# Transposes threaded one by one between the matmuls of all three stages, with the projection's evictions in two parts and the split of the FFN weights moved

**Profiler page.** The page is one execution under the profiler, slowest core; times in us unless marked ns, Lnnn a source line. Parts: engine busy times, 40 slices in busy tenths (PEclk is TensorE's granted clock), DMA queues, the critical chain, the costliest instruction groups (busy, mean ns, idle before and its releaser), DMA issues.

```text
span 1618.4 us, 48057 instructions
## 1 busy us (share of the span) xinstructions
PE 1404.3 (87%) x14109; PEld 1301.8 (80%) x14110; DVE 1174.0 (73%) x2115; ACT 850.6 (53%) x1583; POOL 791.9 (49%) x888
## 2 busy tenths in 40 slices
PE   5799999999969997446639888888999999999997
PEld 5799999999969997334529777777889889898987
DVE  4697777777779998897747655555677777777775
ACT  4475555555533332546626555555556656565664
POOL 1111222222236663227767888888655555555454
PEclk9899999999979999556659999999999999999999
DMA  8557464464314443102242222222211111111121
GB/s 271 216 205 292 141 229 175 148 229 167 136 50 121 120 121 102 61 4 79 77 151 84 92 85 90 83 91 88 70 54 59 59 51 59 54 57 59 44 63 35
DMA packets 80265, 176.81 MB, mean 109 GB/s; under 512 B 11994, under 2 KB 61080, under 8 KB 79582
## 3 DMA queue, kind: packets, MB, share of 16 engines
q1 hardware_dynamic: 55218, 124.38, 23.3%
q0 software_dynamic: 20224, 40.72, 7.2%
q10 hardware_dynamic: 4780, 11.20, 2.1%
HBM read 130.06 MB, written 47.47 MB: 110 GB/s over the span
## 4 chain that ended last, share of the span: by engine, by line
PE 27%; POOL 11%; issue 10%; DMA 5%; DVE 4%; POOLq 1%; DVEq 1%; ACT 1%; ACTq 0%
PE cps L1107 13%; PE cps L1122 12%; POOL rows L757 7%; DMA out<-H 5%; POOL out L1193 2%; DVE bn L808 2%; POOL H L1184 1%; PE cps L1097 1%; PE cps L1098 1%; DVEq L808 1%; POOL H L1183 0%; DVE hTl L864 0%; ACT H L1011 0%; POOLq L746 0%; DVE H L955 0%
## 5 line engine op out<-in xcount | busy, mean ns | idle before, releaser
L1107 PE MATMUL cps<-H,w1s 128*128 128x256 f16 x3150 | 450.7, 274 | 8.8 <-ACT H L1025 5.2
L1122 PE MATMUL cps<-w2s,H 128*128 x3780 | 418.9, 247 | 41.9 <-DVE H L946 30.7
L1025 ACT ACTIVATE H<-cps,b1s 128x256 f32<-128x256 f32 x630 | 297.8, 473 | 273.8 <-PE cps L1107 244.3
L1122 PEld LDWEIGHTS cps<-w2s,H 128*128 128x128 f16 x3780 | 325.4, 98 | 75.5 <-issue 58.4
L1107 PEld LDWEIGHTS cps<-H,w1s 128*128 x3150 | 300.4, 98 | 40.6 <-issue 14.8
L274 PE MATMUL acc<-wp,xh 128*128 128x192 f16 x1176 | 290.8, 247 | 13.0 <-DVE xl L356 12.9
L1193 POOL DMA_INDIRECT out<-H x210 | 225.2, 1072 | 141.6 <-issue 141.0
L276 PE MATMUL acc<-wp,xh 128*128 128x192 f16 x1176 | 290.3, 247 | 0.0
L277 PE MATMUL acc<-wp,xl 128*128 128x192 f16 x1176 | 290.2, 247 | 0.0
L424 POOL COPY H<-xr 128x384 f32<-128x384 f32 x168 | 85.6, 510 | 364.4 <-PE tp L261 348.9
L953 DVE CAST H<-H 128x512 f16<-128x512 f32 x315 | 144.2, 458 | 161.9 <-ACT H L1025 156.8
(11 more groups left out here) (152 smaller groups left out, 2096.5 us busy)
## 6 DMA issues: line engine op xcount, KB each, us to landing
xr<-x SPq DMA_DIRECT2D x84, 896.0 KB, 4.6
H<-rows SPq DMA_DIRECT2D x105, 196.0 KB
skew<-kpad SPq DMA_DIRECT2D x48, 394.0 KB, 3.4
wsplit<-H ACTq DMA_DIRECT2D x1, 5376.0 KB, 14.8
out<-H POOLq DMA_INDIRECT x210
rows<-H,dest POOLq DMA_INDIRECT x197, 2.4
w1s<-wsplit SPq DMA_DIRECT2D x2, 1536.0 KB, 9.5
H<-w ACTq DMA_DIRECT2D x1, 2304.0 KB, 43.2
```

The source lines that it names most:

```text
L1025: act.activation(gel[:, b, :], ps[:, bank, 0:TS], ACT.Gelu, bias=b1s[:, bass.ds(NB * ex + b, 1)], scale=1 / WSCALE).then_inc(gel_done, 1)
L1107: mm = pe.matmul(o, w1s[:, h, bass.ds(ex * HID + part * W1F + b * P, P)], mov, start=(n == 0), stop=(n == 4))
L1122: mm = pe.matmul(o, g[:, s, b, t], w2s[:, h, bass.ds(ex * (NB * D) + b * D, D)], start=(b == 0 and j == 0 and n == 0), stop=(b == NB - 1 a ...
```

**Starting point.**

- median of 3 runs: 1621.0 us (1619.44 to 1621.15)
- span of the profiled execution: 1618.4 us
- TensorE matmul busy: 1404.3 us (87%)
- VectorE, ScalarE, GpSimd busy: 1174.0, 850.6, 791.9 us
- steady projection, 260 to 420 us: TensorE 160.00 of 160, granted clock 1.00
- steady convolution, 480 to 600 us: TensorE 118.40 of 120, VectorE 111.63, granted clock 1.00
- gating, 680 to 760 us: TensorE 39.93 of 80, granted clock 0.59
- FFN, 1100 to 1400 us: TensorE 286.14 of 300, granted clock 0.99

**Computes.**

```python
h = patches(x) @ W_proj.T + b_proj                       # 128 x 196 x 192, sums over 768
h = concat([cls_tok, h], axis=1)                         # 128 x 197 x 192
u = layernorm(h)
h = h + fft_conv(u, implicit_filter(L)) + u * bias       # causal, along the tokens, per channel
u = layernorm(h)
top = argmax(u @ Wg + bg)                                # one of 4 experts for each token
y = gelu(u @ W1[n] + b1[n]) @ W2[n] + b2[n]              # 192 -> 768 -> 192
h = h + y[top]
```

**Change tried.** The transposes, which stood in blocks between the groups of matmuls, are threaded one by one (in the convolution in pairs, one pair per channel) behind single matmuls or channels. In the projection those of step q+2 stand in step q, where those of step q+1 stood ahead of it, and the high and low evictions and their semaphores come in two parts (patches 0 to 3, and 4 to 6). In the convolution those of group g+2 stand inside convolution g. In the FFN those of the next tile stand inside block 2 of layer 1, no longer behind block 1 of layer 2. The split of the FFN weights moves from rows 1 and 2 to rows 2 and 3; GpSimd scales the raw weights and takes the difference, both of which were part of VectorE's instruction and ScalarE's.

```diff
-        SPLIT_ROWS = (1, 3)
+        SPLIT_ROWS = (2, 4)
...
+        PART = ((0, 4), (4, HALF))
...
             def split_high(piece):
+                act.wait_ge(wsp_scaled, piece + 1)
                 v = bass.ds(piece * PIECE, PIECE)
-                act.activation(w_hl[:, 0, v], w_raw[:, v], ACT.Copy, scale=WSCALE).then_inc(wsp_hi, 1)
-
-            def high_part(n, q):
-                act.wait_ge(turned, q + 1)
-                wait(act, half_acc, len(OUT) * (q - 1))
-                act.activation(xh[:, n % 2, :], tp[n % 2][:, 0:HT], ACT.Copy).then_inc(high, 1)
+                act.activation(w_hl[:, 0, v], w_raw[:, v], ACT.Copy).then_inc(wsp_hi, 1)
+
+            def high_part(n, q, c):
+                act.wait_ge(turned[c], q + 1)
+                t = slice(PART[c][0] * P, PART[c][1] * P)
+                act.activation(xh[:, n % 2, t], tp[n % 2][:, t], ACT.Copy).then_inc(high[c], 1)
 
             def order(n, gy, q):
 
                 act.wait_ge(chunk_in[n % KC], 16 * (gy + 1))
-                wait(act, turned, q - 1)
+                wait(act, turned[0], q - 1)
                 dst, src = patches(n, 0)
                 act.activation(dst, src, ACT.Copy).then_inc(ordered[0], 1)
+
+            def step(n, gy, q, last=False):
+
+                high_part(n, q, 0)
+                if not (last and n + 2 >= 2 * KC):
+                    order((n + 2) % (2 * KC), gy + (n + 2) // (2 * KC), q + 2)
+                high_part(n, q, 1)
 
...
             for n in range(2 * KC):
-                high_part(n, n)
-                order((n + 2) % (2 * KC), (n + 2) // (2 * KC), n + 2)
-            act.wait_ge(wraw_in, 64)
+                step(n, 0, n)
+            with act.Fori(1, SPLIT_ROWS[0]) as gy:
+                for n in range(2 * KC):
+                    step(n, gy, 2 * KC * gy + n)
             for g0, g1 in (SPLIT_ROWS, (SPLIT_ROWS[1], G - 1)):
                 with act.Fori(g0, g1) as gy:
                     for n in range(2 * KC):
-                        high_part(n, 2 * KC * gy + n)
-                        order((n + 2) % (2 * KC), gy + (n + 2) // (2 * KC), 2 * KC * gy + n + 2)
+                        step(n, gy, 2 * KC * gy + n)
                         if (g0, g1) == SPLIT_ROWS:
                             split_high(2 * KC * (gy - g0) + n)
...
-            def turn(n, q):
-
-                for c in range(2):
-                    pe.wait_ge(ordered[c], q + 1)
-                wait(pe, low, q - 1)
+            def turn(n, q, i):
+
+                for c, (i0, _) in enumerate(PART):
+                    if i == i0:
+                        pe.wait_ge(ordered[c], q + 1)
+                mm = pe.transpose(tp[n % 2][:, i * P:(i + 1) * P],
+                                  xp[n % 2][i // 4][:, i % 4 * P:i % 4 * P + P], ident[:, :])
+                for c, (_, i1) in enumerate(PART):
+                    if i + 1 == i1:
+                        mm.then_inc(turned[c], 1)
+
+            def project(n, q, hn, ahead=True):
+
+                k, s = n % KC, n % 2
                 for i in range(HALF):
-                    piece = xp[n % 2][i // 4]
-                    mm = pe.transpose(tp[n % 2][:, i * P:(i + 1) * P], piece[:, i % 4 * P:i % 4 * P + P], ident[:, :])
-                mm.then_inc(turned, 1)
-
-            def project(n, q, hn):
-
-                k, s = n % KC, n % 2
-                pe.wait_ge(low, q + 1)
-                for i in range(HALF):
+                    for c, (i0, _) in enumerate(PART):
+                        if i == i0:
+                            pe.wait_ge(low[c], q + 1)
                     for c, (i0, _) in enumerate(OUT):
                         if k == 0 and i == i0:
                             pe.wait_ge(half_out[c], hn)
@@ -278,22 +289,17 @@
                                    skip_group_check=True)
                     if i + 1 in [i1 for _, i1 in OUT]:
                         mm.then_inc(half_acc, 1)
-
-            turn(0, 0)
+                    if ahead:
+                        turn(n, q + 2, i)
+
+            for n in range(2):
+                for i in range(HALF):
+                    turn(n, n, i)
             with pe.Fori(0, G - 1) as gy:
                 for n in range(2 * KC):
-                    q = 2 * KC * gy + n
-                    if n + 1 < 2 * KC:
-                        turn(n + 1, q + 1)
-                    else:
-                        turn(0, q + 1)
-                    project(n, q, 2 * gy + n // KC)
-            gy = G - 1
+                    project(n, 2 * KC * gy + n, 2 * gy + n // KC)
             for n in range(2 * KC):
-                q = 2 * KC * gy + n
-                if n + 1 < 2 * KC:
-                    turn(n + 1, q + 1)
-                project(n, q, 2 * gy + n // KC)
+                project(n, 2 * KC * (G - 1) + n, 2 * (G - 1) + n // KC, ahead=n + 2 < 2 * KC)
...
-            def split_low(piece):
-                dve.wait_ge(wsp_hi, piece + 2)
-                v = bass.ds(piece * PIECE, PIECE)
-                dve.scalar_tensor_tensor(w_hl[:, 1, v], w_raw[:, v], WSCALE, w_hl[:, 0, v], ALU.mult,
-                                         ALU.subtract).then_inc(wsp_lo, 1)
...
-            def low_part(n, q):
-                dve.wait_ge(high, q + 1)
-                dve.tensor_tensor(xl[:, n % 2, :], tp[n % 2][:, 0:HT], xh[:, n % 2, :], ALU.subtract).then_inc(low, 1)
+            def low_part(n, q, c):
+                dve.wait_ge(high[c], q + 1)
+                t = slice(PART[c][0] * P, PART[c][1] * P)
+                dve.tensor_tensor(xl[:, n % 2, t], tp[n % 2][:, t], xh[:, n % 2, t], ALU.subtract).then_inc(low[c], 1)
...
-            def half_steps(half, hn, first=False, last=False, piece=None):
+            def half_steps(half, hn, first=False, last=False):
 
 
                 q0 = KC * hn
-                for k in range(1, KC):
-                    if piece is not None:
-                        split_low(piece + k - 1)
-                    low_part(half * KC + k, q0 + k)
+                for k in range(KC - 2):
+                    for c in range(len(PART)):
+                        low_part(half * KC + k + 2, q0 + k + 2, c)
                     if not first:
-                        statistics(hn - 1, SHARE[k - 1], SHARE[k])
-                tokens_out(hn, 1 + HALF * hn, (0,))
+                        statistics(hn - 1, SHARE[k], SHARE[k + 1])
                 if not last:
-                    if piece is not None:
-                        split_low(piece + KC - 1)
-                    low_part(half * KC + KC, q0 + KC)
-                tokens_out(hn, 1 + HALF * hn, (1, 2))
-
-            low_part(0, 0)
+                    for c in range(len(PART)):
+                        low_part(half * KC + KC, q0 + KC, c)
+                if not first:
+                    statistics(hn - 1, SHARE[KC - 2], SHARE[KC - 1])
+                tokens_out(hn, 1 + HALF * hn, (0, 1))
+                if not last:
+                    low_part(half * KC + KC + 1, q0 + KC + 1, 0)
+                tokens_out(hn, 1 + HALF * hn, (2,))
+                if not last:
+                    low_part(half * KC + KC + 1, q0 + KC + 1, 1)
+
+            for q in range(2):
+                for c in range(len(PART)):
+                    low_part(q, q, c)
             half_steps(0, 0, first=True)
             half_steps(1, 1)
-            for g0, g1 in (SPLIT_ROWS, (SPLIT_ROWS[1], 5), (5, G - 1)):
+            for g0, g1 in ((1, 3), (3, 5), (5, G - 1)):
 
                 if g0 == 3:
                     dve.wait_ge(kpad_out, 16)
@@ -407,8 +414,7 @@
                     dve.wait_ge(wsplit_out, 16)
                 with dve.Fori(g0, g1) as gy:
...
+            def split_low(piece):
+                pool.wait_ge(wsp_hi, piece + 2)
+                v = slice(piece * PIECE, (piece + 1) * PIECE)
+                pool.tensor_tensor(w_hl[:, 1, v], w_raw[:, v], w_hl[:, 0, v], ALU.subtract).then_inc(wsp_lo, 1)
+
+            def scale_raw(piece):
+                v = slice(piece * PIECE, (piece + 1) * PIECE)
+                pool.tensor_scalar(w_raw[:, v], w_raw[:, v], WSCALE, None, ALU.mult).then_inc(wsp_scaled, 1)
+
+            with pool.Fori(1, SPLIT_ROWS[0]) as gy:
+                for n in range(2 * KC):
+                    order(n, gy, 2 * KC * gy + n)
+            pool.wait_ge(wraw_in, 64)
+            for gy in range(*SPLIT_ROWS):
+                for n in range(2 * KC):
+                    piece = 2 * KC * (gy - SPLIT_ROWS[0]) + n
+                    order(n, gy, 2 * KC * gy + n)
+                    scale_raw(piece)
+                    if piece:
+                        split_low(piece - 1)
+            split_low(PIECES - 1)
+            with pool.Fori(SPLIT_ROWS[1], G) as gy:
...
-            def turn(g, s):
-
-                pe.wait_ge(normed, g + 1)
-                wait(pe, evac0, 2 * (g - 1))
-                for c in range(CG):
-                    pe.transpose(tp0[:, s, c * P:(c + 1) * P], u[:, s, c, L1:L], ident[:, :])
```

(100 more changed lines are left out.)

**Predicted.** The prediction took the convolution as decisive, with TensorE and VectorE taking turns instead of working side by side. It summed 1621 - 10 (projection) + 92 (convolution), FFN 0, to 1703 us, 8 in 10 between 1675 and 1765.

**Outcome.** New time over old: 1.0909, so slower.

The changed kernel takes 1768.8 us, median of 4 runs (1765.82 to 1769.93), against 1621.1 us before: a ratio of 1.0909, interval 1.0894 to 1.0925, or 148 us more. It is slower, as forecast, but 4 us above the top of the range.

A forecast was written before the change was run, and what follows sets the result against it.

The forecast's parts named there:

- Slower, by the two engines taking turns: Convolution: TensorE and VectorE take turns, a period of 5.3 to 5.9 us against 3.31, costing 92 to 120 us; slower 0.93.
- the 0.22 us "to the add": Convolution period: 0.22 us from the end of TensorE's channels and transposes to VectorE's add.
- 1.55 us, "at worst" for the scale: Convolution period: VectorE's scale takes 0.97 us without GpSimd beside it, 1.55 us at worst.
- a fall of the clock: Convolution: with TensorE idle 2 us each period its clock may fall, adding tens of microseconds; only lengthened the upper side.
- The projection, forecast at -10 us: Projection: the 8.4 us TensorE wait for raw weights and a few split stalls go, counted as -10 us.
- threading gives nothing in the steady projection: Projection, steady stretch: TensorE is full and a transpose costs the same wherever it stands, so threading gains nothing.
- GpSimd's pieces of the split: Projection: GpSimd's new pieces may give back some of the gain; no size given.
- The FFN, forecast at 0: FFN: the waits stay about the same, 0 us.

**Why the prediction was wrong: the turns were right, the clock was left out of the sum.**

**The main cause.** The forecast was 1703 us, with 1675 to 1765 us as its range; the kernel took 1768.8 us. The change put the convolution's transposes of group g+2 into convolution g, behind its first channel. They wait for VectorE's scale of g+2, and VectorE's order is add g-1, scale g+2, add g, where add g waits for the whole of convolution g. TensorE and VectorE, which had worked side by side in a period of 3.31 us, now took turns, and in these turns TensorE's clock fell as well: 6.5 to 6.8 us in 36 of 45 periods. With the convolution's transposes put back as a block the kernel took 1619.5 us instead of 1768.8, so all of the loss was there: 87.5 us from the turns and 61.8 us from the clock.

**Slower, by the two engines taking turns: right.** The forecast put a period at 5.3 us at full clock (5.9 at worst) and took the lower end, 92 us over 46 groups, into its sum. With the order of the change kept and TensorE's wait filled with eight unread matmuls a group, which held the clock at 1.00, a period was 5.15 us and the kernel took 1707.0 us. That is 87.5 us above the kernel with the convolution put back (1707.0 - 1619.5; the kernel before, measured beside each run, moved by 1.3 us, and such differences are no better than that). The terms fit too: from the first transposes to the add were 2.56 us, as summed, and from the add to the next transposes 2.59 us against 2.75. Two of the readings behind them were loose without effect: the 0.22 us "to the add" is VectorE's idle time there, and 1.55 us, "at worst" for the scale, is about its median, with 2.9 us the longest. And with the transposes threaded as they were but VectorE's scale one group further ahead, the turns were gone: 3.30 us a period, 1620.7 us. Threading by itself cost nothing that shows.

**The clock: the step that failed.** The forecast named a fall of the clock, "tens of microseconds" on the upper side, and, with no reason given, counted it as nothing in the sum and in the likeliest case. It was 61.8 us (1768.8 - 1707.0) and the rule, not the exception. A period holds 1.99 us in which TensorE waits, and its work runs at 2.4 GHz for its first part, then at 1.2 GHz (channels of 0.98 us in place of 0.55, transposes 0.21 us apart in place of 0.11), then at 2.4 GHz again. From the first transposes to the add were 4.20 us in place of 2.56; five periods escaped most or all of this and took 5.08 to 5.17 us. The profile of the kernel before had shown the price of a waiting TensorE twice: 0.59 of the clock in the gating, where it was half busy, and 0.80 in the 25 us around the 8.4 us wait for the weights. The new period had 2 of 5.3 us idle by the forecast's own terms; the lower level belonged in the likeliest case. With 62 us for it the sum would have been 1765 us. Why a few periods escaped, no run shows.

In the Trainium skill, the page "TensorE: Matmul & The Clock Gate", section "HAM oscillation — how this bites in real kernels", describes a loop in which TensorE waits in every turn and falls to the half clock in every turn. The trace agrees that it comes back turn after turn: the granted clock was 0.76 from 480 to 600 us, where it had been 1.00. It differs in the place: there the next piece of work starts at the half clock, here the work started at 1.00, fell to 0.50 and ended at 1.00.

**The projection, forecast at -10 us: mis-sized.** It ended 0.65 us earlier. The front part of the gain came: without the wait for the raw weights TensorE started 280 matmuls from 45 to 70 us in place of 158, and behind the split of the FFN weights, at the eviction of the eighth of 28 half rows, the kernel was 6.6 us ahead (152.38 against 159.00 us). The rest was spent at the half rows that followed, 0.40 us at each. The block of seven transposes, about 0.8 us, had stood between the last matmul into the accumulator and the first that overwrites it, and had covered VectorE's eviction; threaded, it covers it no longer, and VectorE got to the eviction late, behind low parts and statistics. A half row took 15.48 us in place of 15.08. With the eviction moved ahead of those on VectorE (and the convolution put back) it took 14.98 us, the eighth half row was 10.9 us ahead (148.14 us), and the kernel took 1609.7 us, 8.5 to 9.8 us below the same kernel without that move. The statement that threading gives nothing in the steady projection held; that it takes nothing there did not.

**GpSimd's pieces of the split.** The forecast had them cost some of the gain, without a number. A piece's scaling took 1.33 us, its difference 1.04 us and the patch copy 0.50 us, 2.87 us in all, where a step lasts about 2.5 us. Three of the four half rows with the split took 18.70, 16.80 and 16.63 us in place of 15.48, 5.7 us more in all. How much of this is GpSimd's was not separated by a run of its own.

**The FFN, forecast at 0.** 286.85 us of TensorE in 300 us after, 286.14 before, and the kernel with only the convolution put back differs from the kernel before by nothing clear of noise (ratio 0.9994, interval 0.9984 to 1.0003). This held.

**What to carry to other kernels.**

A wait threaded into a stream on an in-order engine holds up all that stands behind it: before moving an instruction earlier, follow its producer's engine back to see whether that engine waits for what is now held up. If two engines come to take turns, count the turn twice, once for the serial chain and once at TensorE's lower clock (2.56 and 4.20 us here). And a block of work that looks idle in the stream may be covering an eviction; see what it covers before it is spread.

**What the runs showed of the hardware.**

TensorE stood idle for 1.99 us in each period of the changed convolution, and its granted clock fell to the lower level again and again (0.76 from 480 to 600 us); with eight unread matmuls in that place, about 1.8 us, it stayed at 1.00 from 490 us on. Work that nobody reads made the kernel 62 us faster.

An fp32 matmul of 56 moving columns between others of its kind took 0.22 us (3.56 us for 16) and appears as two records, as the convolution's fp32 matmuls do, while an fp32 transpose of 128 columns took 0.11 us.

VectorE's scale took 0.97 us when GpSimd was idle, 1.55 us when it ran in part beside GpSimd's subtraction, and 1.86 us with VectorE's scale one group further ahead, where more of it did. Its copy of four or eight values a partition, 0.17 us as a rule, took up to 2.14 us beside GpSimd's split:

```profile
L378 DVE COPY H<-bn x136: 169/171/2142, 43.8 to 463.8; 128x4 f32 x72, 128x8 f32 x48, 128x4 f32<-128x4 f32 x9, 128x8 f32<-128x8 f32 x6
```

In the Trainium skill, the page "SBUF — State Buffer", section "SBUF: two separate sides", says that VectorE, in certain modes or with two SBUF inputs, and GpSimd share one pair of ports under an exclusive lock, which the one that starts first holds for its whole instruction. The trace agrees in part. Two copies of 0.86 us that started at 92.46 and 95.21 us ended within 0.03 us of the end of GpSimd's difference, as if they had waited for it. The 2.14 us one, which started at 111.41 us, ran past two of GpSimd's instructions (1.04 and 0.51 us) and into a third, so waiting for one instruction does not account for it. Whether these copies run in such a mode, no trace here shows.
